# Feed-forward phases of a gated cross-attention block: GpSimd's subtraction as product and addition, and the first product and norm row of the next batch a tile ahead

### What does this kernel compute?

```python
def act_quant(x):
    scale = 127.0 / jnp.clip(jnp.max(jnp.abs(x), axis=-1, keepdims=True), 1e-05)
    return jnp.clip(jnp.round(x * scale), -128, 127) / scale
def bit_linear(x, w):                       # w becomes -1, 0, 1 times a scale
    return jnp.einsum('bsd,hd->bsh', act_quant(x), weight_quant(w))

# x: (4, 1024, 512) float32, hidden width 2048
x = x + tanh(g_xattn) * cross_attention(ctx_2048, layernorm(x), masks)
h = bit_linear(layernorm(x), w1)
h = depthwise_conv1d(h, conv_w, conv_b)     # three taps along the sequence
h = silu(h)
x = x + tanh(g_ffn) * bit_linear(h, w2)
```

### What does the change do?

On GpSimd, `x - MAGIC` is written as `x * 1 + (-MAGIC)`, one tensor_scalar with two operations in place of one with a single operation. The last batch's norm, before a subtraction of the mean and then a product with 1/std in two instructions, becomes one instruction with product and addition; for it ScalarE makes the negated mean (`nmr`) and VectorE multiplies it with 1/std. The lower bound 1e-5 of the hidden maximum is no longer an instruction of its own on each batch: it is a constant 17th row of `hmax`. The first product of unit 16 is issued one unit earlier, and the third norm's diagonal (VectorE) and row (TensorE) stand in the last units of the lead instead of in the first interleaved step.

```diff
-        hmax = sb("hmax", [P, KH, NT], F32)
+        hmax = sb("hmax", [P, KH + 1, NT], F32)
...
             def take_off(m):
...
-                nc.gpsimd.tensor_scalar(int_cells(m), token_cells(m), MAGIC, None, ALU.subtract).then_inc(pool_sub, 1)
+                nc.gpsimd.tensor_scalar(int_cells(m), token_cells(m), ones[:, 0:1], -MAGIC, ALU.mult, ALU.add).then_inc(pool_sub, 1)
             def take_off_halves(m):
...
-                    nc.gpsimd.tensor_scalar(int_half(m, parity), token_half(m, parity), MAGIC, None, ALU.subtract).then_inc(pool_sub, 1)
+                    nc.gpsimd.tensor_scalar(int_half(m, parity), token_half(m, parity), ones[:, 0:1], -MAGIC, ALU.mult, ALU.add).then_inc(pool_sub, 1)
             def last_norm(i):
                 if i == 0:
-                    pool.wait_ge(dve_ln, LN_DVE["rstd"])
+                    pool.wait_ge(dve_ln, LN_DVE["nmr"])
                     pool.wait_ge(sp_xn_in, 16)
-                nc.gpsimd.tensor_scalar(xn[:, i, :], xn[:, i, :], mv2[:, i, 0:1], None, ALU.subtract).then_inc(pool_ln, 1)
-                pool.wait_ge(pool_ln, LN_POOL[f"off{i}"])
-                nc.gpsimd.tensor_scalar(xn[:, i, :], xn[:, i, :], rs2[:, 1, i:i + 1], None, ALU.mult).then_inc(pool_ln, 1)
+                nc.gpsimd.tensor_scalar(xn[:, i, :], xn[:, i, :], rs2[:, 1, i:i + 1], nmr[:, i:i + 1],
+                                        ALU.mult, ALU.add).then_inc(pool_ln, 1)
             def last_integers(i):
...
-                nc.gpsimd.tensor_scalar(xi[:, i, :], xn[:, i, :], MAGIC, None, ALU.subtract).then_inc(pool_ln, 1)
+                nc.gpsimd.tensor_scalar(xi[:, i, :], xn[:, i, :], ones[:, 0:1], -MAGIC, ALU.mult, ALU.add).then_inc(pool_ln, 1)
...
         def act_ln_std(act):
             act.wait_ge(dve_ln, LN_DVE[f"aggr{NT - 1}"])
             act.activation(rs2[:, 0, :], mv2[:, :, 1], ACT.Sqrt, bias=eps).then_inc(act_std2, 1)
+            act.activation(nmr[:], mv2[:, :, 0], ACT.Copy, scale=-1.0).then_inc(act_std2, 1)
...
                 dve.tensor_reduce(hm[:], hmax[:].rearrange("p j i -> p i j"), AX.X, ALU.max).then_inc(dve_d, 1)
                 done(f"hm{b}")
-                dve.tensor_scalar(hm[:], hm[:], 1e-5, None, ALU.max).then_inc(dve_d, 1)
-                done(f"hmc{b}")
                 dve.reciprocal(hsc[:, b % 2, :], hm[:]).then_inc(dve_d, 1)
...
+            dve.memset(hmax[:, KH, :], 1e-5)
             for n in range(KH):
                 first_tap(n)
-                if n >= 2:
+                if n >= 2 and n != KH - 2:
                     biggest(n - 2)
                 dve_scaled(dve, n + 2)
+                if n == KH - 2:
+                    biggest(n - 2)
+                    dve_diagonal(dve, B - 2)
                 if n == 4:
                     dve.wait_ge(act_std2, 1)
                     dve.reciprocal(rs2[:, 1, :], rs2[:, 0, :]).then_inc(dve_ln, 1)
+                    dve.wait_ge(act_std2, 2)
+                    dve.wait_ge(dve_ln, LN_DVE["rstd"])
+                    dve.tensor_tensor(nmr[:], nmr[:], rs2[:, 1, :], ALU.mult).then_inc(dve_ln, 1)
...
                 if m == -1:
                     first_tap(n - 1)
-                    dve_diagonal(dve, B - 2)
...
             for n in range(KH):
                 if n < KH - 3:
                     pe_first(pe, n + 3)
-                elif n == KH - 3:
+                if n == KH - 4:
                     pe_first(pe, KH)
                 elif n == KH - 1:
+                    ln_row(pe, B - 2)
                     pe_first(pe, KH + 1)
                 turn_units(n)
             for m in range(-1, TILE_N):
                 n = 2 * m + 20
                 if n < UNIT_N:
                     pe_first(pe, n)
-                if m == -1:
-                    ln_row(pe, B - 2)
-                else:
+                if m >= 0:
                     second(m, 0)
```

More of the change, by code:

```diff
@@ L461, in flamingo_gated_block @@
                                      if not (w == "r" and i == NT) and not (w == "c" and i == 0)])
-        LN_DVE, _ = counts([f"{w}{i}" for i in range(NT) for w in ("stat", "aggr")] + ["rstd"] + [f"am{i}" for i in range(NT)]
+        LN_DVE, _ = counts([f"{w}{i}" for i in range(NT) for w in ("stat", "aggr")] + ["rstd", "nmr"] + [f"am{i}" for i in range(NT)]
                            + ["amc", "rec"])
@@ L466, in flamingo_gated_block @@
         LN_LAST = {name: (B - 1) * LN_ACT_N + at for name, at in LN_LAST.items()}
-        LN_POOL, _ = counts([f"{w}{i}" for i in range(NT) for w in ("off", "ln")] + [f"{w}{i}" for i in range(NT) for w in ("xr", "xi")])
+        LN_POOL, _ = counts([f"ln{i}" for i in range(NT)] + [f"{w}{i}" for i in range(NT) for w in ("xr", "xi")])
         LN_AT = {m: ("turn", B - 2, m) for m in range(NT // 2)} | {7: ("row", B - 1, 0), 8: ("row", B - 1, 1)} \
@@ L478, in flamingo_gated_block @@
         for n in range(KH):
-            names += [f"c{n}"] + ([f"hmax{n - 2}"] if n >= 2 else []) + [f"g{n + 2}"]
+            names += [f"c{n}"] + ([f"hmax{n - 2}"] if n >= 2 and n != KH - 2 else []) + [f"g{n + 2}"]
+            names += [f"hmax{n - 2}"] if n == KH - 2 else []
         names += [f"hmax{KH - 2}", f"c{KH}"]
@@ L483, in flamingo_gated_block @@
             if m % NT == NT - 1 and m + 1 < TILE_N:
-                names += [f"hmax{n - 3}"] + [f"{w}{(m + 1) // NT}" for w in ("hm", "hmc", "hrec", "hsc", "hdq")]
+                names += [f"hmax{n - 3}"] + [f"{w}{(m + 1) // NT}" for w in ("hm", "hrec", "hsc", "hdq")]
             if m == -1:
```

### Where does the old version spend its time?

One profiled execution on the slowest core, in us unless ns is written; L12 is line 12 of the kernel. 1 busy time (PEld: TensorE's weight loads), 2 busy tenths in 40 slices (PEclk: granted clock), 3 DMA queues, 4 the chain that ended last, 5 costly groups with the idle time before them and its releaser, 6 DMA issues. The chain is left out here.

```text
span 1739.6 us, 23634 instructions
## 1 busy us (share of the span) xinstructions
PE 1601.4 (92%) x8334; PEld 1011.1 (58%) x8370; DVE 1109.2 (64%) x2207; ACT 833.6 (48%) x972; POOL 933.2 (54%) x382
## 2 busy tenths in 40 slices
PE   6899999999999999999999999999997867898865
PEld 5788888888886544555445544554464433555532
DVE  7777636444445777767876787677269756677721
ACT  3223323333331254534573457346758765787832
POOL 1131000000000399956995699569626998998954
PEclk9899999999999999999999999999999988899988
DMA  7777557555544522313232323232351001111111
GB/s 258 254 257 259 209 176 242 194 187 187 187 164 164 194 87 75 111 49 122 87 123 97 122 95 114 86 121 78 128 172 37 19 24 37 37 49 49 50 55 49
DMA packets 116408, 217.67 MB, mean 125 GB/s; under 512 B 10056, under 2 KB 35656, under 8 KB 116304
## 3 DMA queue, kind: packets, MB, share of 16 engines
q1 hardware_dynamic: 116304, 216.31, 35.4%
HBM read 133.16 MB, written 83.12 MB: 124 GB/s over the span
## 5 line engine op out<-in xcount | busy, mean ns | idle before, releaser
L855 POOL TENSOR_TENSOR acc<-acc,pr 128x1024 f32<-128x1024 f32 x188 | 448.7, 2387 | 92.7 <-ACT pr L945 72.1
L945 ACT ACTIVATE pr<-ps,mcol 128x1024 f32<-128x1024 f32 x256 | 275.0, 1113 | 317.1 <-PE ps L1732 316.6
L1217 DVE CUSTOM_DVE_ANT_0 junk<-ps,mbias 128x512 bf16<-128x512 f32 x512 | 332.6, 688 | 105.6 <-PE ps L1705 105.4
L1744 PE MATMUL ps<-pr,vv 128*64 128x512 f32 x1024 | 261.1, 608 | 0.0
L836 POOL MEMSET nmt<- 128x128 f32 x1 | 0.2, 206 | 343.7 <-DVE chl L1460 343.7
L868 POOL TENSOR_SCALAR hi<-hT 128x2048 bf16<-128x2048 f32 x28 | 150.3, 5368 | 24.7 <-ACT hT L1133 20.1
L1705 PE MATMUL ps<-kh,qh 64*128 64x512 f32 x512 | 150.0, 472 | 5.7 <-DVE nmv L1217 4.9
L1705 PEld LDWEIGHTS ps<-kh,qh 64*128 64x128 f32 x512 | 68.4, 184 | 139.7 <-issue 56.4
L862 POOL TENSOR_TENSOR h_first<-h_first,last_tap 128x1023 f32<-128x1023 f32 x43 | 102.4, 2383 | 67.4 <-DVE h_first L1574 60.8
L1984 PE MATMUL ps<-w2q,hq 128*128 128x512 bf16 x505 | 128.7, 399 | 9.7 <-DVE x2t L1603 4.7
L855 POOL TENSOR_TENSOR acc<-pr 128x1024 f32<-128x1024 f32 x32 | 76.6, 2394 | 105.4 <-ACT pr L945 105.4
(11 more groups left out here) (185 smaller groups left out, 3256.0 us busy)
## 6 DMA issues: line engine op xcount, KB each, us to landing
craw<-in_ctxT SPq DMA_DIRECT2D x8, 2048.0 KB, 8.7
xa<-in_x SPq DMA_DIRECT2D x32, 256.0 KB, 4.0
wraw<-in_w1T SPq DMA_DIRECT2D x16, 512.0 KB, 5.8
wraw<-in_w2T SPq DMA_DIRECT2D x16, 512.0 KB, 6.8
q_split<-kqh SPq DMA_DIRECT2D x32, 256.0 KB, 2.0
q_split<-kql SPq DMA_DIRECT2D x32, 256.0 KB, 2.3
base<-lna SPq DMA_DIRECT2D x32, 256.0 KB, 3.7
k_split<-kqh SPq DMA_DIRECT2D x32, 256.0 KB, 2.0
```

Of the source, the lines that this page charges most:

```text
L855: nc.gpsimd.tensor_tensor(acc[:, blk % 2, :], first, pr[:, (8 * blk + j) % NP, :], ALU.add).then_inc(pool_acc, 1)
L945: act.activation(pr[:, u % NP, :], ps[:, 2 * (u % 2):2 * (u % 2) + 2, :].rearrange("p a t -> p (a t)"), ACT.Exp, bias=mcol[:, (u // 64) * ...
L1217: dve.tensor_tensor_reduce(out=(junk1 if n < LEAD and n % 2 else junk)[:, e, :], in0=ps[:, first_bank(n) + e, :], in1=mbias[:, b % 2, kk * ...
L1744: last = pe.matmul(ps[64 * e:64 * e + 64, 6 + blk % 2, :], vv[g % 2][:, j, 64 * e:64 * e + 64], pr[:, u % NP, e * CH:(e + 1) * CH], start= ...
```

### What were the times without the change?

| | |
|---|---|
| time, median of 3 runs | 1736.2 us (1735.6 to 1737.38) |
| profiled execution, own time | 1741.83 us |
| profiled execution, span | 1739.6 us |
| granted TensorE clock, mean | 0.974 |
| TensorE busy | 1601.4 us (92%) |
| VectorE busy | 1109.2 us (64%) |
| GpSimd busy | 933.2 us (54%) |
| ScalarE busy | 833.6 us (48%) |

### Did it help?

The edit saved 3.3% of the run time.

The kernel after takes 1681.0 us (median of 4 runs, 1675.6 to 1682.7) against 1736.8 us before (4 runs): ratio 0.9673, 95% interval 0.9649 to 0.9697, about 56 us less.

A forecast was written before the change was run, and what follows sets the result against it. The prediction took GpSimd to bound the interleaved tiles, then TensorE and ScalarE at about 10.3 us. Norms 24, integers 14, plain tiles 4, batch starts 10, tail 18 and lead with clamp 2 gave 72 us: 1664 us, range 1648 to 1684.

The forecast's parts named there:

- Step 1: GpSimd's new product-and-addition form with bf16 result: 2.7 us for a tile's subtraction, 0.7 for a norm, 0.7 for integers.
- the strongest objection: Strided bf16 form of the subtraction stays at 5.4 us, early row delays the first product; at worst 1738 us.
- Step 2: Tail, where the subtraction stands in a closed chain: seven tiles give 2.6 us each, 18 us.
- Step 3: Interleaved feed-forward tiles: GpSimd sets the pace; once it is short, TensorE and ScalarE hold the tile at about 10.3 us.
- norm tiles: Four interleaved tiles carrying the third norm on GpSimd: from 16.4 to 10.3 us each, 24 us won.
- tiles with integers: About three and a half interleaved tiles with the last batch's integers: from 14.5 to 10.3 us each, 14 us won.
- the stretches between: Twelve plain interleaved tiles: 0.3 us won each, 4 us.
- Step 4: Lead and batch starts: earlier first product, diagonal and row, with the dropped clamp, give 2 us.
- the four starts of a batch: Four batch starts, whose subtraction runs in two halves: 2.5 us won each, 10 us.

### Why the prediction came out as it did

The measured 1681 us lie inside the predicted 1648 to 1684, near its slow end; the forecast gain of 72 us was 56. One step failed, the pace of the interleaved tiles, and a pass cheaper than assumed made up for part of it. With the assumed 2.7 us the six passes of the last batch's chain would have added about 4 us: some 1685 us (estimate), just outside the range. That the time fell inside is in part luck.

Token tiles are numbered 0 to 31, and a batch starts at 0, 8, 16 and 24. A plain tile is one in which GpSimd has neither norm nor integers of the last batch to do.

**The main cause: a GpSimd pass that is quick in one form.** On GpSimd a tensor_scalar with one operation takes 5.37 us on 2048 columns per partition, the same result written as product and addition 1.97 us. Put alone into the kernel before, this form took it from 1735.9 to 1684.1 us, 52 us, where the whole change brings 56. The rest is small and was not taken apart by runs. With the norm's two instructions kept, its four tiles took 53.6 us, filled by GpSimd but for one wait, and with the single instruction 46.4; but the tile behind them took 6.6 and 11.9 us, so that only 1.9 us are left of the fused norm. The dropped clamp, about 0.6 us on VectorE at a batch start, was not run alone.

**Step 1, what the new form costs: right in kind, too dear.** The prediction took 2.7 us for the new pass from a 0.70 us product-and-addition on 512 columns that was already in the trace, by scaling columns, and gave as the strongest objection that a strided bf16 result might lose the speed. It does not: 1.97 us. The step from 512 to 2048 columns adds 1.28 us to 0.69, about 0.83 ns a column behind 0.27 us of fixed cost; the 1.12 us on 1024 columns lie on the same line. So plain scaling of the short pass overstates the long one.

**Step 2, the tail: right mechanism, undersized.** There the pass stands in a closed chain: GpSimd's subtraction, TensorE's transposes, ScalarE's copy and rounding, the next subtraction. In most tiles the wait outside the pass stayed at 3.8 us, and a tile fell from 9.17 to 5.78 us, by the full 3.4 us that the pass lost. Two of the five full periods before lasted 9.58 us: the eight transposes behind the pass took 1.03 us in them where they otherwise took 0.62, and the wait was 4.21 us; after, none did. From tile 25 to the end 21.7 us were won; 18 were predicted, mostly because of step 1.

**Step 3, the pace of the interleaved tiles: the step that failed.** The prediction took GpSimd's 94% busy share (37.59 us of 40) for the bound of every interleaved tile and put 10.3 us as the pace of TensorE and ScalarE under it. The trace of the kernel before already spoke against it: in every plain tile from 17 to 23 GpSimd itself waits 0.5 to 0.6 us for VectorE's tap.

```profile
1612.18 2.38 POOL L862 TENSOR_TENSOR h_third<-h_third,last_tap 128x1023 f32<-128x1023 f32 x1 [0.55 <-DVE h_third L1574]
```

Three lengths of the pass, with the plain tile that goes with each:

| pass of GpSimd | plain tile |
|---|---|
| 7.08 us | 11.7 us, no idle time on GpSimd |
| 5.37 us (before) | 10.67 us |
| 1.97 us (after) | 10.67 us |

A floor of 10.67 us lay just above GpSimd's own 10.1 us and was there before the change. It is a loop of ScalarE and VectorE. ScalarE waits 1.65 us in each tile for VectorE's row scaling of the next unit; on VectorE this scaling stands behind a tap that waits for ScalarE. The same 1.65 us can be read in the kernel before. With only that scaling moved ahead of the tap, the plain tiles of the third batch's loop fell to 9.55 us and the kernel to 1672.5 us. That is also less than the 9.9 us that the prediction had TensorE need per tile. It divided a 40 us window by a count of 3.7 tiles that came from GpSimd's busy time; over four whole tiles TensorE is busy 9.67 us a tile before and 9.50 of 9.55 us with the reordering, so TensorE, without a gap, is now the likely bound (no run tested it).

The price of that step: norm tiles won 19.2 us (24 predicted), tiles with integers 9.0 (14 predicted), and the stretches between lost 5.4 us where 4 were to be won. Norm tiles stood at 11.86 us, which is 10.67 and 1.19: the chain shows VectorE's two maxima for the last batch, 1.19 us, in the same loop, between tap and scaling.

```profile
1391.80 1.28 DVE h_first L1575
1393.08 1.19 DVE floors L1199 x2
1394.27 1.15 DVE ps L1349
```

That reading of the 1.19 us is from the chain and from the sum; no run moved the maxima alone. The trace after bears it out: the first of the four norm tiles has a norm pass but no maxima yet and lasts 10.8 us, and the tile behind the four has maxima but no norm pass and lasts 11.9. Why tiles right behind a stretch filled by GpSimd were shorter before (10.0 us, against 11.9 and 10.5 after) was not tested; a guess is that the other engines had run ahead while they waited for GpSimd. The 6.6 us of that tile with the new form alone, shorter than any loop above, fit the guess.

**Step 4, the earlier product and row: worth nothing.** 2 us were predicted for the earlier product, diagonal and row with the dropped clamp, and 10 for the four starts of a batch, 12 together; the four stretches around the starts won 13.0 us, 11.7 of them with the new form alone, and the first, with the lead, only 0.2. The row's four float32 matmuls hold TensorE for 3.6 us in the last units of the lead, ahead of a product. With the old order and all else as after, the first whole tile came 1.5 us sooner, and the kernel took 1677.4 us (ratio to before 0.9660, interval 0.9638 to 0.9682), not to be told from the whole change by the intervals.

The sum by the traces: 19.2 + 9.0 - 5.4 + 13.0 + 21.7 = 57.6 us (57.7 without rounding), for 24 + 14 + 4 + 12 + 18 = 72. A pass cheaper than assumed gave 4 us more in the tail, and the floor took 19 us back in the interleaved tiles (5 from norms, 5 from integers, 9 in the stretches between).

### What carries over to other kernels?

Before counting on a shorter instruction, look at the engines beside a nearly full one in a single period: a repeated wait of theirs that does not end with the full engine (here ScalarE's 1.65 us for VectorE) marks a second loop, and the gain ends where that loop begins. A short wait of the full engine itself in every period (here GpSimd's 0.55 us) says that the second loop already sets the pace. The tail, where one chain goes through the pass, gives back the full difference per tile; the overlapped part gives only the distance to the next loop. On GpSimd, try product and addition in one tensor_scalar wherever a constant is added to or taken from float32 values, as here.

### What did the runs show of the hardware?

GpSimd's tensor_scalar on 128 x 2048 float32 into bf16 took 5.37 us with one operation, whether subtraction or addition, 7.08 us for subtraction then product, 7.16 us for product then subtraction, and 1.90 us (factor immediate) or 1.97 us (factor from a column) for product then addition. The quick form costs 0.96 ns a column, its fixed cost included, the single operation 2.62 ns. It is as quick with a strided input and bf16 output; with both factors from columns, into float32 on 512 columns, it took 0.77 us. The engine's tensor_tensor tap, 2.36 us on 1023 columns, is 2.31 ns a column.

The Trainium skill, "GPSIMD Engine Reference", section 3.1, gives about 2.6 cycles per element for a two-input operation and reckons with 1.2 GHz, which makes an estimate of 2.17 ns from its figures; the tap's 2.31 ns, fixed cost included, are 6% above it. The same page, section 4.1, calls one-input operations "roughly line-rate". Only product and addition came near that here (0.96 ns), and the one-operation form at 2.62 ns was slower than a two-input addition; here the measurement decides.

In the tail before the change TensorE waited 3.90 us for GpSimd, and the eight matmuls behind that wait took 3.56 us; after it, with waits of 0.5 us, eight took 1.89 us. The mean granted clock was 0.89 from 1680 to 1710 us before and 1.00 from 1630 to 1660 us after. This tile's period fell by the pass alone (3.4 us), so its slower matmuls cost nothing; in the two tiles of 9.58 us the transposes behind the pass were slow as well (1.03 and 1.04 us for eight instead of 0.62), which is the 0.4 us that these tiles lasted longer.

```profile
1682.22 0.62 PE L1958 MATMUL ps<-identb,hi 128*128 128x128 bf16 x8 [3.90 <-POOL hi L868]
...
1682.67 3.56 PE L1984 MATMUL ps<-w2q,hq 128*128 128x512 bf16 x8
```
```profile
1639.95 0.62 PE L1963 MATMUL ps<-identb,hi 128*128 128x128 bf16 x8 [0.54 <-POOL hi L869]
...
1640.41 1.89 PE L1989 MATMUL ps<-w2q,hq 128*128 128x512 bf16 x8
```
